# Third row group's evacuation ahead of the softmax sum; edge columns of five orientations dealt out anew, three tenths of their loads issued by GpSimd

**Profile.** One profiled execution on the slowest core, in us unless ns is written; L12 is line 12 of the kernel. 1 busy time (PEld: TensorE's weight loads), 2 busy tenths in 40 slices (PEclk: granted clock), 3 DMA queues, 4 the chain that ended last, 5 costly groups with the idle time before them and its releaser, 6 DMA issues.

```text
span 1189.6 us, 38670 instructions
## 1 busy us (share of the span) xinstructions
PE 1088.5 (92%) x17124; PEld 792.3 (67%) x17124; DVE 803.9 (68%) x994; ACT 536.9 (45%) x747; POOL 322.7 (27%) x364
## 2 busy tenths in 40 slices
PE   2999999999999999999983689887989999999997
PEld 2999999999999899999951245332434444444443
DVE  6546585685757857477297978689988645466444
ACT  3524736546364563635345857677931212111110
POOL 1374546535464363545410000023300000000000
PEclk9999999999999999999995879989999999999999
DMA  6020020200202010010002445323354654566551
GB/s 211 7 77 4 3 77 3 77 3 3 77 3 77 3 30 16 3 42 3 3 2 54 94 99 129 75 63 74 93 140 131 193 168 107 173 173 192 155 141 41
DMA packets 52116, 89.79 MB, mean 75 GB/s; under 512 B 8795, under 2 KB 36699, under 8 KB 50940
## 3 DMA queue, kind: packets, MB, share of 16 engines
q1 hardware_dynamic: 44264, 80.56, 24.5%
q10 hardware_dynamic: 7700, 6.89, 2.0%
HBM read 36.89 MB, written 11.99 MB: 41 GB/s over the span
## 4 chain that ended last, share of the span: by engine, by line
PE 62%; DVE 22%; ACT 6%; issue 4%; SPq 2%; DMA 2%; DVEq 0%; ACTq 0%
PE psum L1515 27%; PE psum L1768 15%; PE psum L1779 10%; PE psum L1668 4%; DVE small L705 3%; DVE small L672 2%; DMA arena<-arena 2%; PE psum L1570 2%; ACT arena L1206 1%; DVE arena L625 1%; DVE small L586 1%; DVE arena L1004 1%; DVE small L665 1%; DVE psum L664 1%; DVE arena L677 1%
## 5 line engine op out<-in xcount | busy, mean ns | idle before, releaser
L1515 PE MATMUL psum<-arena 128*128 128x64 f16 (+2 forms) x11904 | 511.2, 206 | 24.1 <-DMA arena<-arena 12.6
L1515 PEld LDWEIGHTS psum<-arena 128*128 128x128 f16 x11904 | 493.7, 98 | 39.9 <-DVE arena L625 13.3
L625 DVE TENSOR_TENSOR arena<-psum,arena 128x512 f32<-128x512 f32 x128 | 87.8, 690 | 169.6 <-PE psum L1515 138.4
L1768 PE MATMUL psum<-arena 128*128 128x512 f16 (+2 forms) x936 | 191.5, 365 | 0.0
L1768 PEld LDWEIGHTS psum<-arena 128*128 128x128 f16 x936 | 91.9, 98 | 98.0 <-issue 2.3
L1427 POOL TENSOR_SCALAR arena<-arena,constants_f 128x256 f16<-128x256 f16 x126 | 138.6, 1128 | 0.0
L1423 POOL TENSOR_TENSOR arena<-arena 128x256 f16<-128x256 f32 x63 | 51.4, 816 | 305.7 <-ACT arena L1185 305.7
L1779 PE MATMUL psum<-arena 120*128 120x512 f16 (+1 forms) x528 | 116.9, 379 | 0.4 <-DMA arena<-edge_columns 0.4
L1180 ACT ACTIVATE arena<-arena 128x256 f16<-128x256 f32 x63 | 26.1, 415 | 188.3 <-issue 105.3
L1779 PEld LDWEIGHTS psum<-arena 120*128 120x128 f16 (+1 forms) x528 | 51.3, 97 | 62.5 <-issue 0.9
L1471 POOL TENSOR_TENSOR arena<-arena 128x1024 f32<-128x1024 f32 x16 | 30.4, 1898 | 207.5 <-ACT arena L1327 154.6
(11 more groups left out here) (211 smaller groups left out, 1434.3 us busy)
## 6 DMA issues: line engine op xcount, KB each, us to landing
arena<-in_filter_tables SPq DMA_DIRECT2D x8, 1280.0 KB, 8.6
arena<-arena SPq DMA_DIRECT2D x32, 264.0 KB, 3.9
X<-in_x SPq DMA_DIRECT2D x16, 512.0 KB, 4.8
arena<-arena SPq DMA_DIRECT2D x32, 256.0 KB, 3.9
out<-X SPq DMA_DIRECT2D x16, 512.0 KB, 4.0
arena<-edge_columns SPq DMA_DIRECT2D x90, 80.0 KB
arena<-edge_columns ACTq DMA_DIRECT2D x70, 80.0 KB
arena<-arena SPq DMA_DIRECT2D x32, 140.0 KB, 2.6
```

What stands on the lines that cost most here:

```text
L625: v.tensor_tensor(out_, bank_rows(k), biasrow, ALU.add).then_inc([g.staged0, g.staged1][k], 1)
L1515: last = mm(conv[k][:, c0:c1], win[:, kk, lx, y + e, dx:dx + W, :].rearrange("p w s -> p (w s)"), wt[:, lw, d, w0:w1], start=(n == 0), sto ...
L1768: mm(bank[4 * s + 2 * f + hf][:, C * lo:C * hi], tb[:, f, d + 2, lt], xt[s][:, hf, lx, YP + d + lo:YP + d + hi].rearrange("p y c -> p (y c)"),
```

**Old kernel.**

- median of 3 runs: 1191.78 us (1188.15 to 1192.03)
- profiled execution: 1191.42 us
- its span, first to last instruction: 1189.6 us
- mean granted TensorE clock: 0.976
- busy: PE: 1088.5 us (92%)
- busy: DVE: 803.9 us (68%)
- busy: ACT: 536.9 us (45%)
- busy: POOL: 322.7 us (27%)
- chain that ended last: PE 62%, DVE 22%, ACT 6%, issue 4%, SPq 2%, DMA 2%
- L1515 (row groups): 11904 matmuls
- L1768 and L1779 (filters): 936 and 528 matmuls

**Computes.**

```python
q, k, v = conv3x3(x, wq), conv3x3(x, wk), conv3x3(x, wv)   # layer 0
bias = conv7x7(x, wb)
attn = einsum('bchw,bcjw->bchj', q, k) / 16 + bias
a = softmax(attn, axis=1)                                  # over channels
out = einsum('bchw,bcjw->bchj', v, a)
# layer 1: int8-quantised 3x3 convolution; layer 2: per-sample 3x3 kernels
# layer 3: sample n is filtered by a 21x21 Gaussian pair of orientation n % 8
lstd = normalised local deviation of x (3x3 window)
out = maximum(center_k(x) - lstd * surround_k(x), 0)       # sigma 3.65/0.46 and 10.95/1.37
```

**Modification.** In VectorE's `body`, `evacuate(i, 2, 0)` moves ahead of `softmax_sum`, and each later evacuation up to row group 3 moves up by one place. Edge columns: which lines go to the near and which to the far window now depends on the orientation; in orientations 1 and 7 they are ordered by column in DRAM, and from 5 on rows are mirrored. The first seven tenths of the pieces of each half (rounded up) stay on their issuer, and GpSimd issues the rest after waiting for `edge_out`, with a semaphore of its own that TensorE waits for too. SyncE's and ScalarE's loops are written out. The pieces of 40 partitions before become pieces of 3 to 40.

```diff
+BY_COLUMN = (1, 7)
+EDGE_NEAR = {
+    0: ((1, 0, 40), (2, 0, 40), (3, 0, 40)),
+    1: ((1, 0, 8), (2, 0, 12), (3, 0, 20), (4, 0, 28), (5, 0, 30), (6, 0, 2, 0, 7)),
+    2: ((1, 0, 40), (2, 0, 40), (3, 0, 40)),
+    3: ((2, 20, 15), (3, 0, 40), (4, 0, 40), (5, 0, 30)),
+    4: ((2, 10, 30), (3, 0, 40), (4, 0, 40), (5, 0, 10)),
+}
+EDGE_FAR = {
+    0: ((4, 0, 40), (5, 0, 40), (6, 0, 20), (0, 20, 20)),
+    1: ((0, 2, 2, 0, 10), (1, 8, 32), (2, 12, 28), (3, 20, 20), (4, 28, 12), (5, 30, 10), (6, 0, 2, 7, 3)),
+    2: ((4, 0, 40), (5, 0, 40), (6, 0, 20), (0, 20, 20)),
+    3: ((0, 20, 20), (1, 0, 40), (2, 0, 20), (2, 35, 5), (5, 30, 10), (6, 0, 20)),
+    4: ((0, 20, 20), (1, 0, 40), (2, 0, 10), (5, 10, 30), (6, 0, 20)),
+}
+def edge_line(t, row, column):
+    row = G - 1 - row if t > NT // 2 else row
+    return G * column + row if t in BY_COLUMN else NBW * row + column
...
+        def own_pieces(t, s, h):
+            pieces = list(edge_pieces(t, s, h))
+            return pieces[:len(pieces) - 3 * len(pieces) // 10]
+        def spare_pieces(t, s):
+            for h in range(2):
+                yield from list(edge_pieces(t, s, h))[len(own_pieces(t, s, h)):]
...
             def store_edges(t, s):
...
-                        sp.dma_start(edge_dram[s, h, NBW * r:NBW * r + NBW],
+                        first, last = edge_line(t, r, 0), edge_line(t, r, NBW - 1)
+                        sp.dma_start(edge_dram[s, h, first:last + 1:(last - first) // (NBW - 1)],
...
                 for h in halves:
-                    for part, at_, r0, n, a in ((0, 0, 0, 4, 1), (0, 4, 0, 4, 2), (0, 8, 0, 4, 3),
-                                                (1, 0, 0, 4, 4), (1, 4, 0, 4, 5), (1, 8, 0, 2, 6), (1, 10, 2, 2, 0)):
...
+                    for dst, src in own_pieces(t, s, h):
+                        sp.dma_start(dst, src).then_inc((edge_in if h == 0 else right_in)[s], 16)
...
-            with sp.Fori(0, (NT - 2) // 2) as t2:
...
+            for t in range(NT - 2):
...
                 evacuate(i, 1, 1)
+                evacuate(i, 2, 0)
                 softmax_sum(j)
-                evacuate(i, 2, 0)
+                evacuate(i, 2, 1)
                 softmax_scale(j)
-                evacuate(i, 2, 1)
+                evacuate(i, 3, 0)
                 softmax_low(j, 0)
-                evacuate(i, 3, 0)
+                evacuate(i, 3, 1)
                 softmax_low(j, 1)
-                evacuate(i, 3, 1)
...
             def load_right(t, s):
...
+                for dst, src in own_pieces(t, s, 1):
+                    a.dma_start(dst, src).then_inc([g.right_in0, g.right_in1][s], 16)
...
-            with a.Fori(0, NT - 2) as t:
+            for t in range(NT - 2):
...
+            gp.wait_ge(g.s3x, B)
+            gp.wait_ge(g.s3q, B)
+            for t in range(NT):
+                for s in range(2):
+                    gp.wait_ge([g.edge_out0, g.edge_out1][s], 128 * (t + 1))
+                    for dst, src in spare_pieces(t, s):
+                        gp.dma_start(dst, src).then_inc([g.spare_in0, g.spare_in1][s], 16)
...
                 pe.wait_ge([g.outer_in0, g.outer_in1][s], 32 * (t + 1))
+                pe.wait_ge([g.edge_in0, g.edge_in1][s], edge_loads(t, 0))
+                pe.wait_ge([g.right_in0, g.right_in1][s], edge_loads(t, 1))
+                pe.wait_ge([g.spare_in0, g.spare_in1][s], spare_loads(t))
```

More of the change, by code:

```diff
@@ L50, with edge_parts, edge_count, edge_rows @@
 NPS = 3
-NREAL = 12 * NBW
 KB, KQ, KV, KK = range(4)
 NSIDE, NCENT = 256, 640
+BY_COLUMN = (1, 7)
+EDGE_NEAR = {
[5 rows of a table added]
+}
+EDGE_FAR = {
[5 rows of a table added]
+}
+def edge_line(t, row, column):
+    row = G - 1 - row if t > NT // 2 else row
+    return G * column + row if t in BY_COLUMN else NBW * row + column
+def edge_parts(t, hf):
+    parts = []
+    for part in (EDGE_NEAR[min(t, NT - t)], EDGE_FAR[min(t, NT - t)]):
+        pieces = []
+        for a, *of in part:
+            if len(of) == 2:
+                lines = [range(of[0], of[0] + of[1])]
+                if hf:
+                    lines = [range(40 - of[0] - of[1], 40 - of[0])]
+            else:
+                r0, c0 = of[0], of[2]
+                if hf:
+                    r0, c0 = G - of[0] - of[1], NBW - of[2] - of[3]
+                lines = [range(G * c + r0, G * c + r0 + of[1]) for c in range(c0, c0 + of[3])]
+            pieces.append((6 - a if (t > NT // 2) != (hf == 1) else a, lines))
+        parts.append(pieces)
+    return parts
+def edge_count(part):
+    return sum(len(run) for a, lines in part for run in lines)
+def edge_rows(t, part):
+    place = {edge_line(t, q, c): (q, c) for q in range(G) for c in range(NBW)}
+    at = [(4 * (a - 3) + place[n][0], place[n][1]) for a, lines in part for run in lines for n in run]
+    return np.array(at).T
 def host_constants():
@@ L90, in host_constants @@
         yr = -xx * np.sin(th) + yy * np.cos(th)
+        del rows_in[6:], cols_in[6:], used[6:]
+        for hf in range(2):
+            for part in edge_parts(t, hf):
+                rows, cols = edge_rows(t, part)
+                unused = np.zeros(P - len(rows), int)
+                rows_in.append(np.concatenate([rows, unused]))
+                cols_in.append(np.concatenate([cols, unused]) + (NH if hf == 0 else -NBW))
+                used.append(p < len(rows))
         for cs, m in enumerate((1.0, 3.0)):
@@ L385, in win3, with edge_pieces, edge_loads, spare_loads @@
             return 0 <= tap <= 2
+        def edge_pieces(t, s, h):
+            line = 2 * YN * C
+            for k, part in enumerate(edge_parts(t, h)):
+                at_ = 0
+                for a, lines in part:
+                    n = sum(len(run) for run in lines)
+                    src = edge_dram[s, h, lines[0][0]:lines[0][-1] + 1, :, C * a:C * (a + NY)]
+                    if len(lines) > 1:
+                        src = bass.AP(edge_dram.tensor, src.offset,
+                                      [[G * line, len(lines)], [line, len(lines[0])], [YN * C, 2], [1, C * NY]])
+                    yield edges[s][at_:at_ + n, k, h], src
+                    at_ += n
+        def own_pieces(t, s, h):
[4 more added lines that the diff above has]
+                yield from list(edge_pieces(t, s, h))[len(own_pieces(t, s, h)):]
+        def edge_loads(t, h):
+            return 16 * sum(len(own_pieces(turn, 0, h)) for turn in range(t + 1))
+        def spare_loads(t):
+            return 16 * sum(len(list(spare_pieces(turn, 0))) for turn in range(t + 1))
         @block.sync
@@ L543, in _ @@
             load_tables(1, 1)
[L545 to L551 removed]
+            for t in range(NT - 2):
+                for s in range(2):
+                    prefetch(t + 1, s)
+                    store_out(t, s)
+                load_tables(t + 2, t % 2)
             for s in range(2):
@@ L1772, in rest_of @@
                 def rest_of(f, hf):
[L1773 to L1776, removed]
+                    near, far = (edge_count(part) for part in edge_parts(t, hf))
+                    used = [v for v in (5, 6 + 2 * hf, 7 + 2 * hf) if filled[t, f, v]]
+                    for window in used:
+                        rows = {5: P, 6 + 2 * hf: near, 7 + 2 * hf: far}[window]
+                        src = outer[s][:, hf] if window == 5 else edges[s][0:rows, (window - 6) % 2, hf]
                         for lt, lx in ((0, 0), (0, 1), (1, 0)):
-                            rows = src.shape[0]
                             last = mm(bank[4 * s + 2 * f + hf], tb[0:rows, f, window, lt], src[:, lx],
-                                      start=False, stop=(window == 7 + 2 * hf and lt == 1), skip_group_check=True)
+                                      start=False, stop=(window == used[-1] and lt == 1), skip_group_check=True)
                     return last
```

22 lines of the change are left out of this document (2 added, 20 removed).

**After the run.** Change in run time: -1.6%.

The changed kernel takes 1171.02 us in the median of four runs (1167.12 to 1174.91), the kernel before 1190.17 (1188.15 to 1192.03) beside it: ratio 0.9844 [0.9818, 0.9871]. Forecast were 1166.7 us and a range of 1162.5 to 1174.5. The profiled execution took 1174.91 with a span of 1173.1, so 16.5 us went where the sum had 25.1; by the medians it is 19.2. The sign, both mechanisms and the range held. The likeliest time was 4.3 us too low, and two losses of 7.5 and 4.7 us stand in the trace that the sum did not have. That the range held is in part luck: in the profiled execution the two stages that the diff edits gave 5.2 and 8.7 us, and 1190.17 less these 13.9 is 1176.3, above the range's 1174.5. The other 5.3 us of the medians lie outside these stages, or between executions.

A forecast was written before the change was run, and what follows sets the result against it. TensorE was taken to bound the kernel. Terms 11.7 + 13.0 + 0.6 - 0.2 = 25.1 us off the profiled 1191.42 gave 1166.3, and with the median 0.4 above, 1166.7; range 1162.5 to 1174.5.

The forecast's parts named there:

- The sign: Whole kernel: faster than before, chance 0.92; slower 0.05.
- both mechanisms: Attention pairs: TensorE's gaps before row groups go, net 11.7 us; filters: 60 edge matmuls fewer, 13.0 us.
- The emptying moved ahead: Attention pairs 1 to 6: TensorE's gaps before the third and fourth row groups go, 12.4 us; VectorE's sum 0.61 later.
- What is late next: Pair starts: window copies land at 301.9, TensorE is there at 302.2; 0.7 us lost, bounds 0 and 5.
- rival A: Attention pairs: the copies or GpSimd's fourth group stop TensorE once per pair; 5 us at most, 1171; chance 0.11.
- 60 matmuls less: Filters' edges: far windows empty in five orientations, 60 of 528 matmuls go at 0.216 us each, 13.0 us.
- the first sample's gap: Filters: TensorE's 0.62 us wait before the first sample's edge matmuls goes if a GpSimd issue takes under 2.5 us.
- Third sample: Filters, orientation 1: tightest for edge loads; GpSimd issue taken as 1.3 us, wait of 0.2 us put in.
- Fourth sample: Filters, orientation 1: TensorE wants rows at 939.4 and edges at 951.4, five and more microseconds after they are there.
- B: Filters: a GpSimd issue costs 1.9 to 3.7 us, so edges come late; 1174 at 2.5 us; chance 0.11.
- C: Filters: GpSimd's queue of 80 issues sets the pace; no gain at 3.74 us each, 1228 at 4.2; chance 0.05.
- D: Filters: shortened filters run into VectorE and ScalarE, only the pair gain stays; 1179; chance 0.04.

The follow-up runs named there:

- e7: Changed kernel with window copies issued as their rows come ready and the third orientation's tables' load held back until the right half's edge loads landed: 1161.90 us.
- e8: Changed kernel with window copies issued as their rows come ready and GpSimd issuing six of thirteen loads per half in the second orientation: 1163.86 us.
- e5: Changed kernel with the third orientation's tables' load held back until the right half's edge loads landed: 1.8 us faster than the changed kernel by the medians.

**Why the prediction came out as it did.**

**The emptying moved ahead: right.** Both gaps went where the prediction had them. The sum came 0.60 us later in pair 2, 0.61 by the prediction. The 12.4 us are there once the copies are in time (12.70 in e7).

**What is late next: wrong, this is the step that failed.** "They land at 301.9 [...] Taken: 0.7 lost" took the median landing, 2.5 us, for the landing of the last copy. The next group waits for the last, and that took 4.28. The row itself had its maximum, 4.0, beside the median, hidden until then because TensorE came 2.4 us later. With 4.0 in place of 2.5 the copies land at 303.4, against 302.2. In pair 4 an issue of 1.92 us came on top. The small waits that the prediction did have stood elsewhere: 0.5 us after pair 1 and 0.2 after pair 2, where the trace has none and 1.50. Counted from pair 3's row group 1 the prediction had the last landing at 59.75 (301.9 - 242.15); it was at 62.13 (302.78 - 240.65), with 1.8 of the 2.4 us in the landing. By the waits and the long group the changed kernel lost 6.6 + 1.35 = 8.0 us at the starts; the table has 7.5 (493.18 - 485.68), as the late starts also hid the small gap ahead of row group 2 in pairs 3 to 5 (row groups 1 to 4 of pair 3 take 31.30 us, 31.71 in e7). This is rival A in its place and sign, though not in its size: A had at most 0.9 in each of five pairs, without a long landing and without the slower clock. That the median, 1171.02, is A's 1171 to the digit is luck, since the fourth sample's loss is in it too.

**60 matmuls less: right.** 60 x 0.216 = 13.0, and 0.6 for the first sample's gap, make 13.6; e7 and e8 give 13.5 with no wait.

**Third sample: right.** GpSimd's six loads took it 4.10 us (0.65 for one in the mean, where 1.3 was taken), and the 0.2 us of wait was not there.

**Fourth sample: wrong, the second step.** The prediction said that TensorE wants "its edges at 951.4, five and more microseconds after they are there". By its own numbers the margin was 2: ScalarE's loads began at 936.62 before, so 936.62 + 2.5 + 9 x 0.85 + 2.4 = 949.2. And that sets the landing to 2.4. `high` and the rows were in time, but the last of ten loads was issued at 938.26, 5.5 us before the need, which leaves 3 at a landing of 2.4, and took 8.24 next to the tables' load. The wait and the slow group cost 3.0 + 1.7. Before, that load was issued near the tables' too, and TensorE came later. The prediction listed each queue's issues but not what else is on the DMA engines as the last one lands.

**GpSimd, and rivals B, C and D: out.** 0.65 is a third of the 1.9 where B begins, a sixth of C's. GpSimd's loads landed 2.1 to 3.9 us after their issue, but the next was issued 0.65 us behind, so that time was not in series, as B's estimate of 2.2 each supposed. D's sign, a wait for `xl`, is nowhere in the changed kernel's filters.

The Trainium skill ("SBUF — State Buffer", SBUF: two separate sides) says that GpSimd can't write its descriptors while VectorE is in its two-port mode. The prediction priced that at up to 1.5 us of GpSimd's time per sample and 0.9 of the sum. In the third sample VectorE's two tensor_scalars (0.69 and 0.81 us) run inside GpSimd's six issues. The timeline of DVE:

```profile
912.43 0.69 DVE L1124 TENSOR_SCALAR arena<-arena 128x1024 f32 x1 [0.28 <-DVE X L1152]
914.25 0.81 DVE L1126 TENSOR_SCALAR arena<-arena,small 128x1024 f32<-128x1024 f32 x1 [1.13 <-ACT arena L1436]
```

and GpSimd's line over the six, min/median/max in ns, which run from 911.65 to 915.75:

```profile
L1556 POOL DMA_DIRECT2D arena<-edge_columns x6: 558/594/1021, 911.6 to 915.2; - x6
DMA to landing us min/median/max: 2.3/2.6/3.4
```

The issue of 1.02 us is the second, from 912.2, around the first tensor_scalar; the fifth, from 914.4, takes 0.80 beside the second one; the other four take 0.56 to 0.59. The issues behind these two start at 913.2 and 915.2, just after VectorE's operations end (913.12 and 915.06). The stretches of all samples show the same. Six issues take 4.05 to 4.10 us in the seven samples where both operations fall among them, and 3.40 in the one where none does:

```profile
1055.00 3.40 POOL L1556 DMA_DIRECT2D arena<-edge_columns  x6 [16.25 <-DMA edge_columns<-arena]
...
1067.68 4.05 POOL L1556 DMA_DIRECT2D arena<-edge_columns  x6 [9.28 <-DMA edge_columns<-arena]
```

(VectorE's two start at 1051.15 and 1052.97, and at 1068.40 and 1070.22.) So the trace agrees with the delay in kind, at 0.65 to 0.7 us per sample and not 1.5, and nothing of it reached TensorE: in the third sample GpSimd was through at 915.75, ScalarE only at 921.98. No run moved VectorE's operations, so that they are the cause rests on this coincidence.

**The account.** 25.1 forecast, less 6.6 up to the pairs' end (11.7 - 5.1), less 4.7 in the filters (13.4 - 8.7), plus 2.7 from the middle, is 16.5, as measured in the profiled execution. The medians' 19.2 has 2.7 more; the profiled execution of the changed kernel is the slowest of its four, and nothing shows where the others were faster.

**What to carry to other kernels.**

When a gap of the bounding engine is closed, every wait behind it should be priced by the longest landing that its transfers show, that of the group's last one above all, and by what shares the DMA engines with it, not by the median landing. Issue each transfer of a group as its own data come ready, so that only one stands behind the last write. Judge two profiled executions by the stages that were edited, cut at the same instructions, before believing a difference of whole spans.

**What the runs showed of the hardware that was not expected.**

- A DMA issued by GpSimd took 0.65 us of it in the mean and 0.59 in the median, where a load of the same kind took SyncE or ScalarE 0.80 in the median. In the changed kernel it landed after 2.1 to 3.9 us.
- Six such issues in a row took 3.40 us, and 4.05 to 4.10 where two float32 tensor_scalars of VectorE (0.69 and 0.81 us) fell among them.
- A 40 KB load landed after 8.24 us, with a 1280 KB load issued 0.05 us behind it; GpSimd's 80 loads of the same kind took 2.1 to 3.9. In e8 a small load issued 0.3 us ahead of the 1280 KB landed after 2.7 us, the next, 0.2 us behind it, after 5.7. The 1280 KB load took 10.1 us beside the edges, and 6.0 (e5) and 7.6 (e7) when issued behind those of the right half.
- A group of TensorE behind a wait of 2.62 us ran in 9.34 us where 7.99 is usual. The granted clock was 0.68 in the 4.5 us from 303.02, so part of them at the lower of its two levels (2.4 and 1.2 GHz), and 1.00 in the next 4.5; over 303 to 313 its mean was 0.86. The filters' group behind the wait of 3.00 us ran at 0.80. The groups behind waits of 1.50 and 1.52 took 7.98 and 7.99. Windows of the changed kernel:

```profile
295.00:303.00 8.00, 5.40 (x140) 5.22 (x136) 6.67 (x15) 3.37 (x10) 4.41 (x6) 0.97 0.79 223
303.00:313.00 10.00, 9.98 (x214) 9.44 (x215) 6.70 (x8) 1.66 (x3) 3.82 (x5) 0.86 0.10 38
```

- One of six like issues on SyncE took 1.92 us in the copies for pair 4, and one 1.82 in those for pair 5, where the others took 0.57. No run shows why.
